# SyncE's order in a step: the current channel's edge-row copies first, then weights and store; the next channel's first fills in one set of copies

## What was changed

The late x load of a step moves to the head of the next one; the edge-row copies of the current channel come ahead of weights and store; pairs 0 and 1 of the next channel are copied in one set of six copies, each twice as long, in place of two sets. The semaphores go by set instead of by pair.

```diff
--- before.py
+++ after.py
@@ -54,6 +54,7 @@
 LANE = H + B
 ROW = B + TILES * LANE
 PAIRS = TILES // FILL
+HALO_RUNS = ((0, 2), (2, 1), (3, 1))
 HALO_COPIES = 2 * PARTS
 
 S_MAX = 2.0 ** 60
@@ -446,7 +447,7 @@
     turned = sem("turned")
     hi_done = sem("hi_done")
     lo_done = sem("lo_done")
-    halo_in = [sem(f"halo_in{w}") for w in range(PAIRS)]
+    halo_in = [sem(f"halo_in{run}") for run in range(len(HALO_RUNS))]
     pads_zero = sem("pads_zero")
     taps_loaded = [sem(f"taps_loaded{i}") for i in range(2)]
     conv1_bank = sem("conv1_bank")
@@ -462,11 +463,11 @@
 
 
     EDGE_PIXELS = {"bottom": slice(0, EDGE), "top": slice(H - EDGE, H)}
-    def halo_copy(edge, part, tile, w):
-
-        first = LANE * FILL * w
-        src = tile[EDGE_PIXELS[edge], :, :].rearrange("p (h t) m -> p h (t m)", h=HALVES)[:, :, first:first + LANE * FILL]
-        return halo[edge][EDGE * part:EDGE * (part + 1), :, B + first:B + first + LANE * FILL], src
+    def halo_copy(edge, part, tile, run):
+
+        first, size = (LANE * FILL * n for n in HALO_RUNS[run])
+        src = tile[EDGE_PIXELS[edge], :, :].rearrange("p (h t) m -> p h (t m)", h=HALVES)[:, :, first:first + size]
+        return halo[edge][EDGE * part:EDGE * (part + 1), :, B + first:B + first + size], src
 
     def neighbour(edge, h, k):
 
@@ -544,12 +545,12 @@
                 sp.dma_start(dst.rearrange("a b n -> (a b) n"),
                              strip[v.j][B * q:B * (q + 1), :, :].rearrange("p r w -> p (r w)")).then_inc(stored[v.j], 16)
 
-        def halo_copies(v, w):
-            need(sp, lo_done, FILLS * v.u + HALVES * (w + 1))
+        def halo_copies(v, run):
+            need(sp, lo_done, FILLS * v.u + HALVES * sum(HALO_RUNS[run]))
             for edge in EDGE_PIXELS:
                 for part, tile in enumerate((tile_hi, tile_hi, tile_lo)):
-                    dst, src = halo_copy(edge, part, tile, w)
-                    sp.dma_start(dst, src).then_inc(halo_in[w], 16)
+                    dst, src = halo_copy(edge, part, tile, run)
+                    sp.dma_start(dst, src).then_inc(halo_in[run], 16)
 
         def load_taps(v):
             need(sp, conv1_bank, BANKS * (v.u - 1))
@@ -569,26 +570,26 @@
                              ).then_inc(ready, 16)
 
         def step(turn, j):
-            a, n, o = Unit(turn, j), Unit(turn, j + 1), Unit(turn, j + 6)
+            a, n, w, o = Unit(turn, j), Unit(turn, j + 1), Unit(turn, j + 5), Unit(turn, j + 6)
             b = Unit(turn, j - 1)
-            if o.real and o.c == 0:
-                load_tables(o)
+            if w.real:
+                load(w, 3)
+            if o.real:
+                if o.c == 0:
+                    load_tables(o)
+                load(o, 0)
+                load(o, 1)
+            if a.real:
+                halo_copies(a, 1)
+                halo_copies(a, 2)
             if n.real:
                 load_taps(n)
-            if o.real:
-                for k in range(SPLIT):
-                    load(o, k)
-            if a.real:
-                halo_copies(a, 2)
-                halo_copies(a, 3)
             if b.real:
                 store(b)
+            if o.real:
+                load(o, 2)
             if n.real:
                 halo_copies(n, 0)
-                halo_copies(n, 1)
-            if o.real:
-                for k in range(SPLIT, XCHUNKS):
-                    load(o, k)
 
         units(sp, step)
         store(Unit(TURNS - 1, LOOP - 1))
@@ -912,8 +913,9 @@
             fills = FILLS * v.u + min(HALVES * (w + 2), FILLS)
             for done in (hi_done, lo_done):
                 need(pe, done, fills)
-            for pair in range(min(w + 2, PAIRS)):
-                need(pe, halo_in[pair], 16 * HALO_COPIES * (v.u + 1))
+            for run, (first, _) in enumerate(HALO_RUNS):
+                if first < w + 2:
+                    need(pe, halo_in[run], 16 * HALO_COPIES * (v.u + 1))
             need(pe, taps_loaded[v.slot], 16 * TAPS_LOADS * (LOOP // 2 * v.turn + v.j // 2 + 1))
             out = p1[i % 2]
             left = BC * w
```

## What the kernel has to compute

```python
def _gn(v, G=32, eps=1e-5):
    g = v.reshape(B_, G, C_ // G, H_, W_)
    m = jnp.mean(g, axis=(2, 3, 4), keepdims=True)
    s = jnp.var(g, axis=(2, 3, 4), keepdims=True)
    return ((g - m) / jnp.sqrt(s + eps)).reshape(v.shape)

x = x + _L0_conv_ref(_gn(x), w1, gamma, beta, running_mean, running_var, w2, b2, bias)
# weights of 3x3 from the means of the channels, by image
x = x + _L1_conv_ref(_gn(x), diff_metric)
# kern = _diffusion_kernel(diff_metric): 9x9, depthwise, padding SAME
```

## Baseline

| | before |
|---|---|
| time, median of 3 | 4928.78 us |
| profiled execution, time | 4927.77 us |
| profiled execution, span | 4925.6 us |
| TensorE busy | 3756.0 us (76%) |
| VectorE busy | 3594.2 us (73%) |
| GpSimd busy | 2939.0 us (60%) |
| ScalarE busy | 2358.2 us (48%) |
| granted TensorE clock, mean | 0.938 |
| DMA queue 1, share of 16 engines | 62.3% |

### One profiled run, no edit

The page is one execution under the profiler, slowest core; times in us unless marked ns, Lnnn a source line. Parts: engine busy times, 40 slices in busy tenths (PEclk is TensorE's granted clock), DMA queues, the critical chain, the costliest instruction groups (busy, mean ns, idle before and its releaser), DMA issues.

```text
span 4925.6 us, 127698 instructions
## 1 busy us (share of the span) xinstructions
PE 3756.0 (76%) x47584; PEld 3563.9 (72%) x47584; DVE 3594.2 (73%) x5173; ACT 2358.2 (48%) x4844; POOL 2939.0 (60%) x1111
## 2 busy tenths in 40 slices
PE   0000469988888888888988888888888888888896
PEld 0000468888788888888888888788878888888885
DVE  8999577777676777676776767677767777676773
ACT  0000345555455555555555555555555555555542
POOL 1000677766676667676776666666666766666650
PEclk9999989999999999899999999999999999999998
DMA  9999225666665666565566666665566566556656
GB/s 404 428 428 389 65 73 137 149 148 155 145 147 138 154 149 146 134 159 144 142 150 151 145 145 142 154 147 141 142 153 147 139 147 154 140 142 148 155 137 154
DMA packets 682120, 833.31 MB, mean 169 GB/s; under 512 B 90576, under 2 KB 656560, under 8 KB 656848
## 3 DMA queue, kind: packets, MB, share of 16 engines
q1 hardware_dynamic: 681200, 823.43, 62.3%
q10 hardware_dynamic: 224, 0.70, 0.0%
HBM read 432.69 MB, written 202.46 MB: 129 GB/s over the span
## 4 chain that ended last, share of the span: by engine, by line
PE 57%; SPq 17%; DMA 7%; issue 5%; ACT 2%; DVE 1%; POOL 1%; ACTq 0%; DVEq 0%; POOLq 0%
PE p L893 30%; PE p L935 22%; SPq L552 8%; DMA halo_top<-tile_lo 7%; PE pt L903 4%; SPq L567 3%; SPq L564 2%; SPq L527 2%; ACT xt L606 1%; PE pw L870 1%; DVE level L729 0%; ACT norm L624 0%; POOL band L696 0%; ACT tile_hi L634 0%; DVE tile_lo L809 0%
## 5 line engine op out<-in xcount | busy, mean ns | idle before, releaser
L696 POOL TENSOR_TENSOR band<-mask,wrow 128x1548 f32<-128x1548 f32 x768 | 2461.9, 3207 | 1306.9 <-PE p L893 1300.3
L935 PE MATMUL p<-taps_hi,tile_hi 128*128 128x192 f16 (+2 forms) x4224 | 1060.0, 254 | 495.5 <-DMA halo_top<-tile_lo 495.0
L606 ACT ACTIVATE xt<-xt,table 128x128 f32<-128x128 f32 x3072 | 1212.4, 484 | 235.8 <-DMA xt<-in_x_dram 235.8
L893 PE MATMUL p<-xt,band 128*128 128x127 f32 (+1 forms) x9216 | 1127.4, 279 | 20.3 <-issue 11.4
L634 ACT ACTIVATE tile_hi<-pt 128x512 f16<-128x512 f32 x768 | 443.5, 590 | 1430.5 <-PE pt L903 1430.3
L809 DVE TENSOR_TENSOR tile_lo<-pt,tile_hi 128x512 f16<-128x512 f32 x768 | 512.7, 687 | 792.8 <-ACT tile_hi L634 779.0
L893 PEld LDWEIGHTS p<-xt,band 128*128 128x128 f32 x9216 | 1063.8, 192 | 23.6 <-issue 23.6
L935 PE MATMUL p<-taps_lo,tile_hi 128*128 128x192 f16 (+2 forms) x4224 | 1064.0, 256 | 0.0
L935 PE MATMUL p<-taps_hi,tile_lo 128*128 128x192 f16 (+2 forms) x4224 | 1030.2, 256 | 0.0
L893 PE MATMUL p<-x_hi,band 128*128 128x127 f16 (+1 forms) x9216 | 900.5, 227 | 48.3 <-issue 21.3
L748 DVE STREAM_TRANSPOSE strip<-x1row 128x1024 f32<-128x1024 f32 x384 | 871.8, 2270 | 0.0
(11 more groups left out here) (137 smaller groups left out, 3753.3 us busy)
## 6 DMA issues: line engine op xcount, KB each, us to landing
piece<-in_x_dram SPq DMA_DIRECT2D x96, 2048.0 KB, 21.9
xt<-in_x_dram SPq DMA_DIRECT2D x384, 512.0 KB, 5.1
out_dram<-strip SPq DMA_DIRECT2D x384, 512.0 KB, 7.3
halo_bottom<-tile_hi SPq DMA_DIRECT2D x768, 80.0 KB, 2.5
halo_top<-tile_hi SPq DMA_DIRECT2D x768, 80.0 KB, 2.1
halo_bottom<-tile_lo SPq DMA_DIRECT2D x384, 80.0 KB, 2.1
halo_top<-tile_lo SPq DMA_DIRECT2D x384, 80.0 KB, 2.1
taps_hi<-padded_taps SPq DMA_DIRECT2D x96, 124.0 KB
```

What stands on the lines that cost most here:

```text
L606: ins = nc.scalar.activation(xt[k][:, i, :], xt[k][:, i, :], ACT.Identity, bias=table[v.gslot][:, 1, b:b + 1], scale=table[v.gslot][:, 0, ...
L696: nc.gpsimd.tensor_tensor(band_words(q).rearrange("p (n a j) -> p n a j", n=n, j=K0), t["mask0"][:].rearrange("p (a j) -> p a j", j=K0).un ...
L893: ins = nc.tensor.matmul(p0[q % 2][:, b, first:last], band, x[:, image, first + dx - 1:last + dx - 1], start=n == 0, stop=n == len(work) - 1)
L935: ins = nc.tensor.matmul(dst, data, taps, start=n == 0, stop=n == len(work) - 1, skip_group_check=True)
```

## A guess before measuring

TensorE was taken to bound the kernel, standing still each step until the edge rows' copies land (495.5 us). 4929 - 430 (shorter wait) - 45 (faster matmuls) + 25 (new waits) = about 4480 us, with 4390 to 4640 holding 8 times in 10.

## On the chip

The edit saved 3.5% of the run time.

The changed kernel takes 4754.6 us (median of 4 runs, 4739.43 to 4759.53) against 4924.8 us before: a ratio of 0.965, with a 95% interval of 0.9624 to 0.9676. The forecast was 4480 us with 4390 to 4640 as its range: the direction held, but 170 us came instead of 445 us.

A forecast was written before the change was run, and what follows sets the result against it.

The forecast's parts named there:

- The first step that failed: At the first bank: 25 us of new waits, as both first sets start only 6.6 us before the step's end.
- The second step that failed: Current channel's edge-row copies: the last lands about 2 us after issue, near 10 us of the step, leaving 0.7 us wait.
- The third step that failed: Before the third bank: copies start near 3.5 us of the step instead of 8.9, saving 4.5 us in 96 steps, 430 us.
- The term for slow matmuls: Bank behind the wait: 30 matmuls took 3.18 us, the next bank's 1.73; a third of 1.45 us returns, 45 us.
- The rival: Double-size copies issue and land twice as slowly; TensorE waits 4 us at first bank, 1 at third; near 4950 us; slower 0.05.

## Afterwards

### Why the forecast had the direction right and the size wrong

The kernel gained 170 us and not 445 chiefly because the shortened wait let VectorE's small operations meet GpSimd's products, by which they are held (154 us come back when they are not), and because the copies that TensorE waits for land late behind x loads (158 us come back when two of these go out later).

**The mechanism held.** The forecast said that TensorE stands still once a step until the current channel's edge-row copies have landed, because SyncE issues them behind weights and x loads though their data are ready. In the changed kernel the first copy follows 0.01 us after VectorE's last operation on the fills (2426.24 and 2426.25), 3.8 us into the step where 3.5 was forecast, and TensorE's wait for the copies fell from 495.0 to 178.5 us. With nothing but the weight copies moved, the kernel before takes 4812.0 us, so this reordering gives 113 of the 170 us gained. The single set for the next channel's first fills gives little: with it split in two again the changed kernel takes 4779.6 us instead of 4754.6.

**The first step that failed: "against it I put 25 us for new waits at the first bank".** At the first bank, outside the last four steps, the waits for copies rose only from 1.0 to 7.0 us in all. New waits came at another place and five times as large as forecast: once in three channels TensorE's transposes of the next channel's first fill wait for ScalarE's normalised data, mostly 4.4 us each time, 131.1 us in all where it was 7.1. The cause is on VectorE. Five operations on 128x1 that make the group's scale and offset took 0.15 to 0.37 us each on average in the kernel before; now two of them take 2.2 and 2.5 us, as they start while GpSimd runs a product of 3.2 us (it makes the banded weights of the 3x3 convolution) and end only when it ends. In the kernel before they ran, but for one execution in 32, in a gap of GpSimd, which had itself waited for TensorE: the wait that the change shortened had kept the two engines apart. With one operand of these operations moved to PSUM the changed kernel takes 4600.4 us, 154 us less, while the same edit in the kernel before changes nothing (4920.7 against 4923.0 us). So more than half of the missing 275 us went there, and it is not for VectorE's amount of work: with that edit it runs 32 instructions more.

The Trainium skill, "SBUF — State Buffer", section "Who interferes with whom", states that a VectorE instruction with two SBUF inputs contends with a GpSimd instruction that reads SBUF, and that the second to be issued blocks until the first ends. The trace agrees: a VectorE product that started 0.17 us into a band product took 3.05 us and ended within 0.02 us of it, and with one input in PSUM all took 0.16 to 0.17 us on average although 30 or 31 of 32 started inside a band product.

**The second step that failed: "the last lands about 2 us on".** The forecast took the landing time of the page's median, 2.1 us, and so had 0.7 us of wait left in a step, 67 us in all. It was 178.5 us. One reason is that the critical copies landed 3.7 us behind their issue (the median in the chain of waits): three x loads of 512 KB had gone out just ahead of them. With two of those loads issued behind the set, the last copy lands in 2.2 us, the wait is 89.3 us and the kernel takes 4597.1 us, 158 us less. The 2.1 us was the median over all copies of one kind; those that TensorE waited for landed later in the kernel before too, 3.4 us by the median in its chain (4.53 us in one step and 2.53 us in the next of the stretch that was read). By its size, 158 us, this is the other half of the missing gain.

The Trainium skill, "DMA: Bandwidth & Descriptors", section "Queues, rings and completion order", states that on each DMA engine the descriptors of one ring are consumed in ring order. The runs agree: all these transfers are on one queue, and the order of issue alone moved the landing from 3.7 to 2.2 us. Whether the copies stood behind the loads in the ring or shared the DMA engines' time with them, no run here separates.

**The third step that failed: "4.5 us saved in each of 96 steps".** The forecast had the set of copies start at 3.5 us of a step instead of 8.9 and took this for every step. The 8.9 us came from a step in which SyncE also issues three loads of the group's tables, which happens once in three channels; in the next step the copies start at 5.8 us. Over 90 steps of the kernel before, counted from the x load that stands at the head of the step, the set starts at 9.1 us (median) in the 30 steps with table loads and at 5.7 us in the other 60, with a mean of 7.2 us; in the changed kernel it starts at 3.8 and 3.9 us, with a mean of 3.9. So the copies start 3.3 us earlier on average and not 5.4, while the last of them lands 3.4 us (median over all steps, whether TensorE waited or not) behind its issue in both kernels. TensorE's wait fell by just as much, 316.5 / 96 = 3.3 us a step. The moment at which TensorE stood ready was off as well: the forecast took the mean wait of 5.2 us from a step in which it was 6.83 us, and so had TensorE ready at 10.6 us where it was 9.0. This step was measured in the traces; no run was made for it.

**The term for slow matmuls was too large while waits remained, and too small once they were nearly gone.** The forecast gave 45 us back for matmuls that no longer follow a wait. In the changed kernel TensorE's busy time fell by 9 us, since a wait of 2 to 3 us remained in many steps and the bank behind it still took 2.42 us against 1.74. The slow matmuls are those at a lower granted clock. In the kernel before, the bank behind the wait of 6.83 us and the bank after it (stretch in us, its length, TensorE busy, granted clock, DMA share, GB/s):

```profile
2468.57:2471.75 3.18, 3.18 (x32) 0.50 0.88 201
2473.98:2475.71 1.73, 1.73 (x33) 1.00 1.40 279
```

The first ran at 0.50, the lower level of 1.2 GHz, the second at 1.00, 2.4 GHz. Of the banks with 27 to 30 matmuls, those behind a wait for the copies were 91 in the kernel before, with a mean of 2.92 us at a clock of 0.59; 58 in the changed kernel, 2.44 us at 0.76; and 43 with both edits (one operand in PSUM, two x loads behind the set), 1.93 us at 0.98. The others took 1.90 us at 1.00 in the kernel before. In the changed kernel the others were slower, 2.01 us at 0.96, and with both edits back at 1.90 us: the wait of the transposes cost clock too. So TensorE's busy time for the same matmuls fell, against the changed kernel, by 50 us with one operand in PSUM, 58 us with two x loads behind the set, and 104 us with both. With the weight copies alone moved it had not fallen at all (3757.3 us).

**The rival did not occur.** It had single copies of twice the size taking twice as long to issue and to land, and TensorE waiting 4 us at the first bank. Issuing six large ones took 4.0 us in the step that was read (2415.85 to 2419.87), no longer than six small ones, and by the medians they landed in 2.8 to 3.3 us, where the small ones of the kernel before took 2.1 to 2.5.

With both edits the kernel takes 4453.9 us: what was behind the first two failed steps was worth 301 us together, nearly the sum of the two alone (154 + 158). That this is so near the 4480 us of the forecast is in part luck: the wait for the copies fell by 407 us in place of 430, TensorE's busy time by 113 us in place of 45, and its wait for VectorE's read-outs in the 3x3 convolution, which the forecast did not have, grew from 3.9 to 64.4 us. Of the 88.0 us of waiting for copies that are left, 31.4 us stand before the first bank in the last four steps. Of the 57 us that the changed kernel gains beyond the moved weight copies, the single set accounts for some 25, with intervals that just touch; that the earlier x loads give the rest was not tried by itself.

### What to carry to other kernels

Before a long wait is taken away, look at what the other engines do during it: pairs of engines that hardly ever met may meet afterwards, and tiny operations on a chain can pay the most, so give VectorE's small operations one PSUM operand where GpSimd is busy. Take the landing time of a transfer from the chain at the place that matters, not from the page's median, compare the step that you read with its neighbours before you multiply it by the number of steps, and put bulk loads behind the small copies that something waits for. A wait of TensorE costs more than its length, as the matmuls behind it are slow (2.92 us for a bank instead of 1.90), and here most of that surplus came back only when the waits were nearly gone.

### What the runs showed of the hardware

- A VectorE product of two 128x1 columns in SBUF, 0.16 us by itself, took up to 3.20 us when it started inside a GpSimd product of 3.2 us, and 0.16 to 0.17 us with one operand in PSUM. One that started (at 684.53 us of the changed kernel) in a shorter GpSimd product with two of 3.2 us right behind it took 6.90 us, to the end of the last. The reciprocal just ahead of them, with a single SBUF input, took 0.24 us at most, though 28 of its 32 executions started inside such a product.
- A copy of 160 KB between SBUF tensors was issued in 0.60 us, as one of 80 KB is, and landed in 2.8 to 3.3 us, beside 2.6 to 3.1 us for those of 80 KB in the same kernel.
- The same 47584 matmuls were busy for 3756 us in the slowest kernel of these and 3643 us in the fastest, while the mean granted clock went from 0.938 to 0.979. That mean takes in idle stretches: with the weight copies alone moved it was 0.951, and they were busy for 3757 us.
- In the kernel before, a bank of 30 matmuls right after TensorE had stood idle for 6.83 us took 3.18 us at a granted clock of 0.50 (1.2 GHz); the bank after it took 1.73 us at 1.00 (2.4 GHz).
